# Attention and router scratch in accumulator banks, the norm's reciprocal on ScalarE, head sums by whole tiles

### What does this kernel compute?

```python
qkv = x @ w_qkv.T + b_qkv                      # q, k, v by heads
q_prime = elu(q) + 1.0
k_prime = elu(k) + 1.0
kv_cumsum = cumsum(einsum('bhtd,bhte->bhtde', k_prime, v), axis=2)
context = einsum('bhtd,bhtde->bhte', q_prime, kv_cumsum)
norm = einsum('bhtd,bhtd->bht', q_prime, cumsum(k_prime, axis=2))
x = layernorm(x + (context / (norm[..., None] + 1e-6)) @ w_out.T + b_out)
probs = softmax(x @ router_kernel)             # 8 experts
weights, indices = top_k(probs, 2); weights = softmax(weights)
# expert e: (silu(x @ gate[e]) * (x @ up[e])) @ down[e]
x = layernorm(x + sum over the two chosen experts of weight * expert(x))
```

### Which lines change?

`rnrm`, the router's `rev`, `l2`, `m1` and `rtot` move from SBUF into the accumulator bank CK, and attention's `mv` into the bank OP. Since CK is overwritten in every group, `choose` copies `rev` from SBUF anew for each batch. The last stage gets an `mv2` of its own in SBUF. The addition of epsilon and the reciprocal on VectorE are replaced by Ln (with epsilon as bias) and Exp (with scale -1) on ScalarE, `inverse_norm`, placed between `logits_out` and `x_out`. `contract` handles a whole tile (two half-tiles, 1024 elements per partition) in one instruction, and `zz` gets a fourth buffer. `cumulate_k` and `out_project` wait for the last reader of the scratch in their bank.

```diff
-        mv = sb("mv", [P, 2, TILES, 2])
+        mv2 = sb("mv2", [P, 2, TILES, 2])
-        zz = sb("zz", [P, 3, HALF])
+        zz = sb("zz", [P, 4, HALF])
...
+        rnrm = CK[:, 0:TILES * HEADS]
+        at = TILES * HEADS
+        rev, l2 = (CK[:, at + n * BT * E:at + (n + 1) * BT * E].rearrange("p (t e) -> p t e", e=E) for n in (0, 1))
+        at += 2 * BT * E
+        m1, rtot = CK[:, at:at + BT], CK[:, at + BT:at + 2 * BT]
+        mv = OP[:, 0:2 * TILES * 2].rearrange("p (n j s) -> p n j s", n=2, s=2)
...
             def cumulate_k(g):
                 pe.wait_ge(S["qk_d"], 2 * g + 2)
-                wait(pe, S["qn_d"], g)
+                wait(pe, S["qs_d"], g)
...
             def transpose_ctx(t):
-                pe.wait_ge(S["ctx_d"], 8 * (t + 1))
+                pe.wait_ge(S["ctx_d"], TILES * (t + 1))
...
             def out_project(t):
                 pe.wait_ge(S["cT_s"], t + 1)
-                wait(pe, S["r1_d"], t)
+                wait(pe, S["nb_d"], t)
...
+            def inverse_norm(g):
+                act.wait_ge(S["nrm_d"], g + 1)
+                wait(act, S["rn_d"], g)
+                nc.scalar.activation(lnn[:], nrm[:], ACT.Ln, bias=c_epsn[:]).then_inc(S["lnn_d"], 1)
+                act.wait_ge(S["lnn_d"], g + 1)
+                wait(act, S["qs_d"], g)
+                nc.scalar.activation(rnrm, lnn[:], ACT.Exp, scale=-1.0).then_inc(S["rn_d"], 1)
...
                     layernorm_1(t)
                     x1_out(t)
                     logits_out(t)
+                if n is not None:
+                    inverse_norm(n)
                 if u + 2 < G:
                     x_out(u + 2)
...
             def norm_b(g):
                 dve.wait_ge(S["qn_d"], g + 1)
-                wait(dve, S["nrme_d"], g)
+                wait(dve, S["lnn_d"], g)
                 reduce(nrm[:], qn[:].rearrange("p j (h d) -> p (j h) d", d=D), AX_X, ALU.add).then_inc(S["nrm_d"], 1)
-                dve.wait_ge(S["nrm_d"], g + 1)
-                wait(dve, S["rn_d"], g)
-                ts(nrm_e[:], nrm[:], EPS_NORM, None, ALU.add).then_inc(S["nrme_d"], 1)
 
             def norm_c(g):
-                dve.wait_ge(S["nrme_d"], g + 1)
-                wait(dve, S["qs_d"], g)
-                nc.vector.reciprocal(rnrm[:], nrm_e[:]).then_inc(S["rn_d"], 1)
                 dve.wait_ge(S["rn_d"], g + 1)
...
             def apply_q(g, i):
...
-                wait(dve, S["ctx_d"], h - 2)
+                wait(dve, S["ctx_d"], h // 2 - 1)
...
-                tt(zz[:, h % 3, :].rearrange("p (h e d) -> p h e d", e=D, d=D),
+                tt(zz[:, h % 4, :].rearrange("p (h e d) -> p h e d", e=D, d=D),
...
-            def contract(g, i):
-                h, j, side = 8 * g + i, i // 2, i % 2
-                dve.wait_ge(S["ap_d"], h + 1)
+            def contract(g, j):
+                m = TILES * g + j
+                dve.wait_ge(S["ap_d"], 2 * m + 2)
                 wait(dve, S["cT_p"], g - 1)
-                reduce(ctxt[:, g % 2, j, side * 64:side * 64 + 64], zz[:, h % 3, :].rearrange("p (n d) -> p n d", d=D),
+                reduce(ctxt[:, g % 2, j, :],
+                       zz[:, 2 * m % 4:2 * m % 4 + 2, :].rearrange("p i (n d) -> p (i n) d", d=D),
                        AX_X, ALU.add).then_inc(S["ctx_d"], 1)
...
             def choose(k):
...
+                wait(dve, c, at)
+                nc.vector.tensor_copy(rv, rev_s[:, 0:nt, :]).then_inc(S["rev_d"], 1)
                 dve.wait_ge(S["lg_s"], first + n)
-                wait(dve, c, at)
                 reduce(m1[:, 0:nt], lg, AX_X, ALU.max).then_inc(c, 1)
...
                     if g is not None:
                         apply_q(g, i)
-                    if i > 0 and g is not None:
-                        contract(g, i - 1)
+                    if i > 0 and i % 2 == 0 and g is not None:
+                        contract(g, i // 2 - 1)
                     if i == 0 and t is not None:
-                        contract(t, 7)
+                        contract(t, TILES - 1)
```

More of the change, by code:

```diff
@@ L84, in attn_moe_kernel @@
         c_mone = sb("c_mone", [P, 1])
-        rev = sb("rev", [P, BT, E])
+        c_epsn = sb("c_epsn", [P, 1])
+        rev_s = sb("rev_s", [P, BT, E])
         dst1 = sb("dst1", [P, NT], U32)
@@ L106, in attn_moe_kernel @@
         nrm = sb("nrm", [P, TILES * HEADS])
-        nrm_e = sb("nrm_e", [P, TILES * HEADS])
-        rnrm = sb("rnrm", [P, TILES * HEADS])
+        lnn = sb("lnn", [P, TILES * HEADS])
         qs = sb("qs", [P, 2, TILES, C])
         pf = sb("pf", [P, PF, HALF])
-        zz = sb("zz", [P, 3, HALF])
+        zz = sb("zz", [P, 4, HALF])
         ctxt = sb("ctxt", [P, 2, TILES, C])
@@ L122, in attn_moe_kernel @@
         lgs = sb("lgs", [P, 2, BT, E])
-        m1 = sb("m1", [P, BT])
-        lm = sb("lm", [P, BT * (E + 1)])
         key = sb("key", [P, BT, E])
@@ L127, in attn_moe_kernel @@
         oh = sb("oh", [P, 2, BT, E])
-        l2 = sb("l2", [P, BT, E])
+        lm = sb("lm", [P, BT * (E + 1)])
+        ed = sb("ed", [P, BT])
         eq2 = sb("eq2", [P, BT, E])
@@ L131, in attn_moe_kernel @@
         tot = sb("tot", [P, BT])
-        rtot = sb("rtot", [P, BT])
         dlt = sb("dlt", [P, BT])
-        ed = sb("ed", [P, BT])
         edp = sb("edp", [P, BT])
@@ L183, in attn_moe_kernel @@
         LG = banks("LG")
-        names = """gp_c gp_s gp_i dv_c w_in bi_in b1_d raw_g raw_u hi_w lo_w wp_st pad_st
-            xT_p xT_s qkv_p exv_d qk_d ck_p qn_d nrm_d nrme_d rn_d qs_d pr_d cum_p ap_d ctx_d
+        rnrm = CK[:, 0:TILES * HEADS]
[4 more added lines that the diff above has]
+        mv = OP[:, 0:2 * TILES * 2].rearrange("p (n j s) -> p n j s", n=2, s=2)
+        names = """gp_c gp_s gp_i dv_c rev_d w_in bi_in b1_d raw_g raw_u hi_w lo_w wp_st pad_st
+            xT_p xT_s qkv_p exv_d qk_d ck_p qn_d nrm_d lnn_d rn_d qs_d pr_d cum_p ap_d ctx_d
             cT_p cT_s op_p r1_d st_d mv_d ln_d rs_d nb_d x1_d x1T_p x1T_s x1b_d lg_p lg_s
@@ L522, in _ @@
             nc.scalar.preload_act_table_set("natural_log_exp_and_others")
-            act.wait_ge(S["gp_i"], 4)
+            act.wait_ge(S["gp_i"], 5)
             act.wait_ge(S["dv_c"], 4)
@@ L574, in _ @@
                 act.wait_ge(S["mv2_d"], TILES * (g + 1))
-                nc.scalar.activation(lnv[:, g % 2, :], mv[:, g % 2, :, 1], ACT.Ln, bias=c_eps[:]).then_inc(S["ln2_d"], 1)
+                nc.scalar.activation(lnv[:, g % 2, :], mv2[:, g % 2, :, 1], ACT.Ln, bias=c_eps[:]).then_inc(S["ln2_d"], 1)
                 act.wait_ge(S["ln2_d"], g + 1)
@@ L621, in norm_c @@
                    qk[:, g % 2, :, 0:C].rearrange("p j (h d) -> p j h d", d=D),
-                   rnrm[:].rearrange("p (j h o) -> p j h o", o=1, h=HEADS).to_broadcast([P, TILES, HEADS, D]),
+                   rnrm.rearrange("p (j h o) -> p j h o", o=1, h=HEADS).to_broadcast([P, TILES, HEADS, D]),
                    ALU.mult).then_inc(S["qs_d"], 1)
@@ L679, in choose @@
                 dve.wait_ge(c, at + 2)
+                dve.wait_ge(S["rev_d"], k + 1)
                 stt(out=k1, in0=l3, scalar=0.0, in1=rv, op0=ALU.is_ge, op1=ALU.mult).then_inc(c, 1)
@@ L875, in shift_2 @@
                 wait(dve, S["res_d"], TILES * (g - 1))
-                stt(out=nb[:, g % 2, :], in0=mv[:, g % 2, :, 0], scalar=-1.0, in1=rstd[:, g % 2, :],
+                stt(out=nb[:, g % 2, :], in0=mv2[:, g % 2, :, 0], scalar=-1.0, in1=rstd[:, g % 2, :],
                     op0=ALU.mult, op1=ALU.mult).then_inc(S["nb2_d"], 1)
@@ L890, in _ @@
                     dve.wait_ge(S["st2_d"], 2 + TILES * g + j + 1)
-                    nc.vector.bn_aggr(mv[:, g % 2, j, :], stats[:, j, :]).then_inc(S["mv2_d"], 1)
+                    nc.vector.bn_aggr(mv2[:, g % 2, j, :], stats[:, j, :]).then_inc(S["mv2_d"], 1)
                 if g > 0:
@@ L936, in _ @@
             nc.gpsimd.memset(c_mone[:], -1.0).then_inc(S["gp_i"], 1)
-            nc.gpsimd.iota(rev[:], pattern=[[0, BT], [-1, E]], base=E, channel_multiplier=0,
+            nc.gpsimd.memset(c_epsn[:], EPS_NORM).then_inc(S["gp_i"], 1)
+            nc.gpsimd.iota(rev_s[:], pattern=[[0, BT], [-1, E]], base=E, channel_multiplier=0,
                            allow_small_or_imprecise_dtypes=True).then_inc(S["gp_i"], 1)
```

### Where does the old version spend its time?

One profiled execution on the slowest core, in us unless ns is written; L12 is line 12 of the kernel. 1 busy time (PEld: TensorE's weight loads), 2 busy tenths in 40 slices (PEclk: granted clock), 3 DMA queues, 4 the chain that ended last, 5 costly groups with the idle time before them and its releaser, 6 DMA issues.

```text
span 758.9 us, 8962 instructions
## 1 busy us (share of the span) xinstructions
PE 555.7 (73%) x2408; PEld 375.6 (49%) x2408; DVE 479.4 (63%) x1140; ACT 218.1 (29%) x476; POOL 448.1 (59%) x454
## 2 busy tenths in 40 slices
PE   4977879688787987797786740599999999990000
PEld 2444435344444544454443440488888888890000
DVE  1786697768786977966887751255555555550755
ACT  2142222222222132222222220133333333330565
POOL 3442438739557667386396475067777777775331
PEclk9998999879998897987997655699999999995555
DMA  7002301002201011221010017357777776733685
GB/s 235 0 16 118 119 14 37 31 21 85 84 30 42 18 32 39 93 66 36 12 32 21 25 53 231 129 193 243 246 226 235 230 247 230 225 128 117 194 238 150
DMA packets 49461, 85.79 MB, mean 113 GB/s; under 512 B 7106, under 2 KB 31684, under 8 KB 49284
## 3 DMA queue, kind: packets, MB, share of 16 engines
q1 hardware_dynamic: 40196, 65.40, 26.9%
q0 software_dynamic: 9088, 18.76, 7.2%
q10 hardware_dynamic: 128, 1.07, 0.5%
HBM read 54.07 MB, written 34.30 MB: 116 GB/s over the span
## 4 chain that ended last, share of the span: by engine, by line
PE 30%; POOL 25%; DVE 18%; issue 15%; DMA 5%; ACT 4%; DVEq 1%; SPq 0%; POOLq 0%; ACTq 0%
POOL ytok L994 20%; PE CUM L333 10%; PE CUM L335 6%; PE QKV L314 5%; DVE ctxt L639 4%; POOL disp L921 4%; DMA pf<-ytok 3%; ACT x L498 2%; DVE qs L620 2%; PE OP L354 2%; DVE stats L649 2%; PE TX L361 2%; DVE nb L660 1%; ACT xin L582 1%; DVE r L645 1%
## 5 line engine op out<-in xcount | busy, mean ns | idle before, releaser
L910 POOL TENSOR_TENSOR pf<-qk,v 128x512 f32<-128x512 f32 x128 | 137.5, 1079 | 116.9 <-PE CUM L335 103.6
L994 POOL DMA_INDIRECT ytok<-yo,xt x156 | 151.2, 970 | 75.1 <-issue 46.9
L333 PE MATMUL CUM<-pf,tri 128*128 128x512 f32 x256 | 143.9, 654 | 2.1 <-DVE zz L631 2.1
L631 DVE TENSOR_TENSOR zz<-CUM,qs 128x512 f32<-128x512 f32 x128 | 87.8, 686 | 87.3 <-PE CUM L335 76.9
L921 POOL DMA_INDIRECT disp<-x,slot x64 | 65.7, 1026 | 61.4 <-DVE slot L758 49.9
L866 DVE TENSOR_TENSOR raw<-CUM,raw 128x512 f32<-128x512 f32 x78 | 53.9, 692 | 60.8 <-PE CUM L432 60.8
L639 DVE TENSOR_REDUCE ctxt<-zz 128x64 f32<-128x512 f32 x128 | 86.2, 674 | 0.0
L570 ACT ACTIVATE raw<-QKV 128x512 f32<-128x512 f32 x78 | 46.7, 599 | 108.3 <-PE QKV L432 90.2
L335 PE MATMUL CUM<-pf,ones 128*128 128x512 f32 x128 | 75.1, 671 | 0.0
L921 POOL DMA_INDIRECT disp<-x1b,slot x64 | 65.4, 1022 | 12.8 <-issue 12.6
L314 PE MATMUL QKV<-wqkv,xT 128*128 128x384 f32 x128 | 59.3, 548 | 15.3 <-DVE qk L596 14.4
(11 more groups left out here) (155 smaller groups left out, 1022.4 us busy)
## 6 DMA issues: line engine op xcount, KB each, us to landing
split<-wpk SPq DMA_DIRECT2D x39, 640.0 KB
xt<-disp SPq DMA_DIRECT2D x39, 260.0 KB, 4.1
pf<-ytok SPq DMA_DIRECT2D x16, 512.0 KB, 4.5
xin<-x SPq DMA_DIRECT2D x16, 256.0 KB, 2.9
wpk<-split SPq DMA_DIRECT2D x1, 4096.0 KB, 11.4
out<-xin SPq DMA_DIRECT2D x16, 256.0 KB, 2.5
ytok<-yo,xt POOLq DMA_INDIRECT x156
fill<-raw SPq DMA_DIRECT2D x2, 1040.0 KB, 6.3
```

The costliest lines, as they stand in the source:

```text
L333: last = mm(dst, tri[:], pf[:, h % PF, :], start=True, stop=not second)
L631: tt(zz[:, h % 3, :].rearrange("p (h e d) -> p h e d", e=D, d=D), CUM[:, h % 2 * GT:(h % 2 + 1) * GT].rearrange("p (h e d) -> p h e d", e= ...
L910: gtt(pf[:, h % PF, :].rearrange("p (h e d) -> p h e d", e=D, d=D), k4.to_broadcast(shape), v4.to_broadcast(shape), ALU.mult).then_inc(S[" ...
L994: nc.gpsimd.indirect_dma_start(ytok, bass.IndirectOffsetOnAxis(xt[:, b % XTB, j, DST_COL:DST_COL + 1].bitcast(U32), 0), yo[:, b % YB, j, : ...
```

### What were the times without the change?

| what | value |
|---|---|
| median of 3 runs | 756.79 us (756.53 to 760.57) |
| profiled execution, its own time | 760.6 us |
| its span in the trace | 758.9 us |
| TensorE matmul busy | 555.7 us (73%) |
| VectorE busy | 479.4 us (63%) |
| ScalarE busy | 218.1 us (29%) |
| GpSimd busy | 448.1 us (59%) |
| 200 to 240 us, within attention: TensorE, VectorE, ScalarE, GpSimd busy | 31.55, 34.18, 8.89, 25.15 us |
| chain that ended last, shares | TensorE 30%, GpSimd 25%, VectorE 18%, issue 15% |

### Did it help?

Change in run time: -5.1%.

The changed kernel takes 722.41 us in the median of 4 runs (718.48 to 724.20) against 758.2 us for the kernel before in the same comparison; the ratio found by the comparison is 0.9491 (95% interval 0.944 to 0.9542; the two medians alone divide to 0.953). The last shift of attention starts at 404.77 us in the trace, against 441.65 before, and what follows it lasts 317.0 us against 317.2. All of the gain is in the attention steps.

A forecast was written before the change was run, and what follows sets the result against it. It took alternating waits between TensorE and VectorE, neither saturated, to bound attention. Of about 2.8 us VectorE savings per group, about 0.9 us would count, 14 us in sixteen groups, giving 743 us, range 729 to 755.

The forecast's parts named there:

- The direction: Whole kernel: faster by over 0.5% at chance 0.80, within 0.5% at 0.11, slower at 0.09.
- the durations: VectorE in attention: multiply by inverse norm 1.75 to 0.68 us, shift 0.77 to about 0.2, whole-tile sum 1.2.
- the sum: Sixteen attention groups: about 0.9 us saved in each, 14 us in all.
- this term: VectorE in attention: multiply, shift, reciprocal and sums together save about 2.8 us per group, not all on the path.
- the count per group: Attention group's path: 0.2 us at the head, 0.5 to 0.6 for the shift, 0.1 to 0.3 for new order.
- the slack at the head of a group: Group head: projection starts when xT's copy ends; 0.6 to 0.8 us delay leaves 0.2 us gain.
- the shift's mean duration: Shift of four numbers, ahead of x1's transposition: 0.77 us, mostly waiting for GpSimd, expected to become about 0.2.
- the later copy of xT: Group head: two ScalarE steps before this copy delay TensorE's projection by 0.6 to 0.8 us, eating most of the multiply's return.

### Why was the prediction wrong?

**The direction and the durations were right, the sum was too small by more than half.** The prediction said that VectorE would lose about 2.8 us per group and that 0.9 us of it, 14 us in sixteen groups, would reach the end. The kernel lost 36 us (758.2 to 722.41, ratio 0.9491). VectorE's busy time fell by 40.8 us, from 479.4 to 438.6, or 2.55 us per group, so this term was right; the share of it that counts was not.

**The main cause is that VectorE was relieved in the steps that hold a router batch.** There VectorE was busy for 23.3 of 28.9 us in the windows shown, by its durations part of it in waits for GpSimd, with TensorE waiting in turn for its results. The change takes this to 18.8 to 19.0 us, and those steps fell from a mean of 28.95 to 23.92 us. Six such steps in the steady part give 30 us. Steps without a router batch gave 1.2 us each, close to the 0.9 that had been counted. What shows that the relief of VectorE is needed is a pair of kernels with the same half-clock time (time at 1.2 instead of 2.4 GHz for TensorE), 51 us in attention: the kernel before with extra matmuls, whose results nobody reads, takes 752.64 us, the changed kernel 722.41.

**The step that failed is the count per group.** The prediction counted 0.9 us as on the path in every group; in the steps with a router batch it was 5.0. It read the slack at the head of a group from one group of the timeline, and that group holds no router batch. It also took the shift's mean duration, 0.77 us, for every group's: in the kernel before the shift took 0.15 to 0.16 us in eight of the sixteen steps and 1.67 to 1.80 in four of those with a router batch, where TensorE then idled for 4.1 to 4.2 us ahead of the transposition of x1 and went on at a lower granted clock (0.82 over the step). A mean over two kinds of steps described neither. The sum also put two terms at nothing: the router's instructions, and TensorE's clock, though the same matmuls came to be busy 20 us less.

**That the later copy of xT would take most of the multiply's gain back was wrong.** The prediction put 0.6 to 0.8 us on it. In the changed kernel the copy starts 0.63 us after the logits' copy, against 0.49 before, so the delay is 0.14 us, since ScalarE had been waiting there anyway. With the inverse norm on ScalarE and in a bank as the only change the kernel took 747.77 us (ratio 0.9828); with it in a bank but still computed on VectorE 760.60 (0.9988).

**The parts do not add up; one reason is that waits for GpSimd, taken from one instruction, appear in others with two inputs in SBUF.** This is clearest with the router's operands alone put back in SBUF: the kernel took 741.98 us, with the router's subtraction at 1.37 us instead of 0.22 and the steps with a router batch at 27.7 us instead of 23.9. The whole-tile sums alone made the kernel slower (1.0105): they save 8.8 us, and the router's key and comparison went from 0.29 and 0.22 to 1.54 and 1.31 us. Moving mean and variance alone gained nothing (ratio 1.0018), and there the moved waits explain only part: about 5 us appeared in other instructions, in single instances such as one router's key of 1.90 us among others of 0.29, and the remaining loss of 6 us on VectorE brought nothing. Within the whole each part is needed: without mean and variance in a bank the kernel took 730.39 us, without whole-tile sums 739.47.

The Trainium skill, page "SBUF — State Buffer", section "Who interferes with whom", says that a VectorE instruction with two SBUF inputs contends with a GpSimd instruction that reads SBUF, and that one with at most one SBUF input does not, outside VectorE's two-port modes. The traces agree with that rule: with one operand in a bank the multiply took 0.69 us in all sixteen groups, where with both in SBUF it had taken 0.69 to 2.28.

**TensorE's clock alone does not make the gain; it may carry a part, whose size is open.** Its half-clock time in the attention steps fell from 91 to 51 us. TensorE was busy 20 us less there with the same matmuls, and the steps became 37 us shorter. With three matmuls of unused result ahead of the transposition of x1, the kernel before also had 51 us, and took 752.64 us (ratio 0.9942); VectorE was then busy for 24.1 us in a step of 29.1, and TensorE waited 3.26 us for its features where it had waited 1.25. So without VectorE's relief the clock is worth some 4 us. With it the clock seems to be worth more: the changed kernel with the same matmuls had 14 us at half clock and took 707.71 us, 8 us less by the ratios and 15 by the medians. And with mean and variance alone back in SBUF VectorE was busy for 438.8 us, as in the changed kernel, the half-clock time was 63 us instead of 51, and the kernel took 730.39 us, 8 more; the shift's own wait is 3 of these. How the 36 us divide is not shown, because no run has all of VectorE's relief at the clock of the kernel before; an estimate from these runs is that 4 to 15 of them pass through the clock.

What stays open: the inverse norm was not put back on VectorE within the whole, and the router's operands were not moved alone, so their shares are known from one side only. The whole-tile sums' shorter duration and their new order were never run apart. Why moving mean and variance alone, and the whole-tile sums alone, raised the half-clock time from 91 to about 110 us is not explained. The waits for GpSimd are inferred from durations, and from ends that fall 0.03 to 0.1 us behind a product on GpSimd; no run slowed or removed the products.

### What carries over to other kernels?

Where VectorE and GpSimd work at the same time, count all VectorE instructions with two inputs in SBUF in the stage, the small ones too, and try moving an operand of every one of them; here curing some sent part of the wait to the others. Read the slack from each kind of step apart, and compare a group's shortest and longest instance before its mean is put into a sum. When two engines release each other in turn, try relieving both: here the clock paid little until VectorE was relieved. A part that gains nothing alone can be needed in the whole, so leave each one out of the full change before it is dropped.

### What did the hardware show unexpectedly?

An instruction of VectorE on 128x4 elements took up to 1.80 us beside GpSimd and 0.15 us with one operand in an accumulator bank. The four instances of 1.67 to 1.80 us had begun within a scatter's issue and then outlasted the whole following product of 1.07 us as well. How far into the issue mattered: in the kernel before, eight multiplies by the inverse norm that began 0.40 to 0.42 us into a scatter's issue took 2.25 to 2.28 us, and two that began 0.12 and 0.25 us into one took 0.69.

Filling TensorE's idle stretch with matmuls that nobody reads took the half-clock time from 91 to 51 us and made the kernel before 0.6% faster; on the changed kernel the same matmuls took it from 51 to 14 us and were worth 8 us by the ratios, 15 by the medians (722.41 to 707.71; the ratios' intervals overlap slightly).
